# Attention and expert layer in one kernel: preparation of expert group 0, the gate broadcasts, a variance chain and eight normalisations placed elsewhere

**Trace summary.** The page is one execution under the profiler, slowest core; times in us unless marked ns, Lnnn a source line. Parts: engine busy times, 40 slices in busy tenths (PEclk is TensorE's granted clock), DMA queues, the critical chain, the costliest instruction groups (busy, mean ns, idle before and its releaser), DMA issues.

```text
span 735.1 us, 22079 instructions
## 1 busy us (share of the span) xinstructions
PE 697.7 (95%) x5988; PEld 427.8 (58%) x5988; DVE 601.9 (82%) x1547; ACT 541.3 (74%) x1931; POOL 586.8 (80%) x873
## 2 busy tenths in 40 slices
PE   5898999998999999999889998999999999999997
PEld 4666777776677777667544443444444444444443
DVE  7899999998899988999778897776777766777753
ACT  5698999999899999999745545555655555655553
POOL 3568988889988878887568877888888888888885
PEclk9899999999999999999999999999999999999999
DMA  9422222222222222222557878988889987889973
GB/s 348 152 63 56 70 61 71 65 66 58 66 67 67 66 64 68 58 61 68 144 117 173 185 176 200 225 198 197 193 205 214 231 206 183 199 201 212 238 190 92
DMA packets 69696, 102.37 MB, mean 139 GB/s; under 512 B 16896, under 2 KB 52096, under 8 KB 69120
## 3 DMA queue, kind: packets, MB, share of 16 engines
q1 hardware_dynamic: 68624, 96.99, 54.2%
q10 hardware_dynamic: 1008, 4.59, 1.5%
HBM read 96.31 MB, written 5.24 MB: 138 GB/s over the span
## 4 chain that ended last, share of the span: by engine, by line
PE 62%; ACT 15%; DVE 11%; issue 6%; POOL 2%; DMA 2%; ACTq 0%; POOLq 0%; DVEq 0%; SPq 0%
ACT soft L671 9%; PE ps L570 7%; PE ps L572 7%; PE ps L571 7%; PE ps L586 7%; PE ps L588 7%; PE ps L587 7%; PE ps L454 3%; PE ps L377 2%; PE ps L433 2%; ACT xn L684 2%; PE ps L410 2%; DMA mask_in<-in_mask 2%; PE ps L423 2%; PE ps L389 2%
## 5 line engine op out<-in xcount | busy, mean ns | idle before, releaser
L1284 POOL TENSOR_TENSOR hid_lo<-hid,hid_hi 128x512 f16<-128x512 f32 x256 | 293.1, 1161 | 63.1 <-ACT hid_hi L770 50.5
L770 ACT CAST hid_hi<-hid 128x512 f16<-128x512 f32 x256 | 156.9, 618 | 155.7 <-DVE hid L1108 155.6
L1108 DVE SCALAR_TENSOR_TENSOR hid<-ps,gates_wide 128x512 f32<-128x512 f32 x256 | 175.9, 688 | 92.9 <-PE ps L572 66.7
L671 ACT ACTIVATE soft<-ps,negmax 128x77 f32<-128x77 f32 x512 | 171.8, 425 | 17.2 <-DVE negmax L950 17.1
L671 ACT ACTIVATION_READ_ACCUMULATOR soft<-ps,negmax 128x1 f32 x512 | 143.3, 304 | 0.0
L1233 POOL TENSOR_TENSOR wmain<-soft,prob_g 128x512 f32<-128x512 f32 x64 | 76.1, 1190 | 47.4 <-ACT soft L671 46.9
L570 PE MATMUL ps<-x_hi,keys_hi 128*128 128x512 f16 x256 | 97.0, 379 | 0.9 <-DVE x_all L962 0.9
L586 PE MATMUL ps<-hid_hi,values_hi 128*128 128x512 f16 x256 | 97.0, 379 | 0.7 <-ACT hid_hi L770 0.4
L588 PE MATMUL ps<-hid_lo,values_hi 128*128 128x512 f16 x256 | 97.0, 379 | 0.0
L587 PE MATMUL ps<-hid_hi,values_lo 128*128 128x512 f16 x256 | 97.0, 379 | 0.0
L572 PE MATMUL ps<-x_hi,keys_lo 128*128 128x512 f16 x256 | 97.0, 379 | 0.0
(11 more groups left out here) (175 smaller groups left out, 1534.5 us busy)
## 6 DMA issues: line engine op xcount, KB each, us to landing
gates_wide<-gates_dram SPq DMA_DIRECT2D x256, 256.0 KB, 7.4
mask_in<-in_mask SPq DMA_DIRECT2D x64, 128.0 KB, 2.1
ctxT<-in_ctx SPq DMA_DIRECT2D x64, 102.5 KB, 2.0
probT<-in_fsideT SPq DMA_DIRECT2D x64, 64.0 KB, 2.0
out<-keys_raw SPq DMA_DIRECT2D x16, 256.0 KB, 7.9
prob_g<-in_fside SPq DMA_DIRECT2D x64, 38.5 KB, 1.8
x_all<-in_x SPq DMA_DIRECT2D x1, 1280.0 KB, 16.5
keys_raw<-in_keys ACTq DMA_DIRECT2D x1, 1024.0 KB, 10.8
```

Of the source, the lines that this page charges most:

```text
L671: v = act.activation(soft[:, p, h * KEYS:(h + 1) * KEYS], ps[:, bank_lg[r], (h - 4 * r) * KEYS:(h - 4 * r + 1) * KEYS], ACT.Exp, bias=negm ...
L770: act.copy(hid_hi[:, f % RING, :], hid[:, f % LAG, :]).then_inc(hhi_ready, 1)
L1108: dve.scalar_tensor_tensor(hid[:, f % LAG, :], ps[:, bank_u[f % UP], :], 0.0, gates_wide[:, f, :], ALU.max, ALU.mult).then_inc(hid_ready, 1)
L1284: pool.tensor_tensor(hid_lo[:, f % RING, :], hid[:, f % LAG, :], hid_hi[:, f % RING, :], ALU.subtract).then_inc(hlo_ready, 1)
```

**Starting point.**

| what | value |
| --- | --- |
| median of 3 executions | 736.98 us (736.68 to 737.8) |
| the profiled execution | 737.05 us, span 735.1 us |
| TensorE busy | 697.7 us, 95% |
| VectorE busy | 601.9 us, 82% |
| ScalarE busy | 541.3 us, 74% |
| GpSimd busy | 586.8 us, 80% |
| transfers | 102.37 MB, mean 139 GB/s |
| chain that ended last | TensorE 62%, ScalarE 15%, VectorE 11% |

**Reference program.**

```python
def reference(x, ctx, group_prob, mask, g_xattn, g_ffn, wq, bq, wk, bk, wv, bv, wo, bo, expert_sel, keys, values):
    # x 64x128x128, ctx 64x77x128, group_prob and mask 64x128x77; 16 heads of 8; 32 experts of 64, top 4
    q, k, v = split_heads(layernorm(x) @ wq + bq), split_heads(ctx @ wk + bk), split_heads(ctx @ wv + bv)
    logits = q @ k.T / sqrt(8) + (1.0 - mask) * -1e9
    attn = softmax(logits) * group_prob
    x = x + tanh(g_xattn) * (merge_heads(attn @ v) @ wo + bo)
    xt = layernorm(x).reshape(-1, 128)
    gates = sigmoid(xt @ expert_sel.T)
    gate_full = gates where among the 4 largest of the row, else 0
    scores = relu(einsum('nd,edf->nef', xt, keys)) * gate_full[:, :, None]
    return x + tanh(g_ffn) * einsum('nef,efv->nv', scores, values).reshape(64, 128, 128)
```

**Change tried.** It sets LAST from 44 to 40, so that all of the preparation of group 0 lies four steps earlier and steps 40 to 43 are written out too. SyncE stores the gates at its turn k = 54, issues the reloads of every turn first and then one broadcast pair a turn (k = 55 to 61), the eighth after them, and waits for the store only ahead of the first broadcast. The eight operations of the variance in group 2 are laid one a block over blocks 8 to 15, and the roots go to blocks 8 to 15 of group 3. The normalisation of groups 0 and 1 (eight operations of 128x128) moves from ScalarE to GpSimd. ScalarE and VectorE write out groups 3 and 4, which were in their loops.

```diff
-LAST = 44
+LAST = 40
 NORMED, TURNED, SELECTED, GATED, OUT = LAST, LAST + 4, LAST + 6, LAST + 7, LAST + 14
...
 (SyncE)
-            with sp.Fori(0, B // UNROLL - 1) as i:
+            with sp.Fori(0, (OUT - 2) // UNROLL) as i:
                 for j in range(UNROLL):
                     reload(i * UNROLL + j, j % 2, j)
...
             def keep(i, p):
                 sp.wait_ge(gates_copied, i + 1)
                 sp.dma_start(gates_dram[p].rearrange("e j n -> j e n"),
                              gates_all[:]).then_inc(gates_stored, 16)
-                sp.wait_ge(gates_stored, (i + 1) * 16)
             def widen(i, p, c):
+                if c == 0:
+                    sp.wait_ge(gates_stored, (i + 1) * 16)
...
-            keep(0, 0)
-            for k in range(B - UNROLL, B - 2):
-                widen(0, 0, k - B + UNROLL)
-                reload(k, k % 2, k % RING4, with_ctx=False)
-            for c in range(2, BLOCKS // CUT):
-                widen(0, 0, c)
+            for k in range(OUT - 2, B - 2):
+                if k == OUT:
+                    keep(0, 0)
+                reload(k, k % 2, k % RING4, with_ctx=k < B - RING4)
+                if k > OUT:
+                    widen(0, 0, k - OUT - 1)
+            widen(0, 0, BLOCKS // CUT - 1)
...
 (ScalarE, extra(t))
-                if t == NORMED:
-                    act.wait_ge(x1_ready, 2 * TILES)
-                if NORMED <= t < NORMED + TILES:
-                    v = normal(0, t - NORMED)
-                    if t == NORMED + TILES - 1:
-                        v.then_inc(x2_ready, 1)
-                if t == SELECTED + 2:
-                    act.wait_ge(xt_done, 1)
-                if SELECTED + 2 <= t < SELECTED + 2 + TILES:
-                    v = normal(1, t - SELECTED - 2)
-                    if t == SELECTED + 1 + TILES:
-                        v.then_inc(x2_ready, 1)
...
-            for i in range(3):
+            for i in range(4):
                 body(i, i % 2)
             act.wait_ge(norm_ready[5], 1)
-            with act.Fori(1, GROUPS // 2 - 2) as k:
+            body(4, 0)
+            with act.Fori(2, GROUPS // 2 - 2) as k:
...
 (VectorE)
+            def late_variance(k):   # k = 0..6: the seven operations of variance(5), one for each k
+                ...
+                if k == 7:
+                    root_guess(5)
+            def late_root(k):
+                if k in (0, 2, 4):
+                    root_square(5, k // 2)   # the first two operations of root_better(5, k // 2)
+                if k in (1, 3, 5):
+                    root_step(5, k // 2)     # the last two
+                if k == 7:
+                    offsets(5, 13)
...
                     if isinstance(i, int) and i == 2:
                         if f == 8:
                             dve.wait_ge(bn2_ready, B)
-                            variance(5)
-                        if f == 11:
-                            root_guess(5)
-                            root_better(5, 0)
-                        if f == 12:
-                            root_better(5, 1)
-                        if f == 13:
-                            root_better(5, 2)
-                            offsets(5, 13)
+                        late_variance(f - 8)
+                    if isinstance(i, int) and i == 3:
+                        late_root(f - 8)
...
-            with dve.Fori(1, GROUPS // 2 - 1) as k:
+            body(3, 1, 1)
+            body(4, 0, 1)
+            with dve.Fori(2, GROUPS // 2 - 1) as k:
...
 (GpSimd, extra(t))
+                if t == NORMED:
+                    pool.wait_ge(norm_ready[4], 1)
+                    pool.wait_ge(x1_ready, 2 * TILES)
+                if NORMED <= t < NORMED + TILES:
+                    normal(0, t - NORMED)
+                if t == SELECTED + 2:
+                    pool.wait_ge(xt_done, 1)
+                if SELECTED + 2 <= t < SELECTED + 2 + TILES:
+                    normal(1, t - SELECTED - 2)
...
+            def normal(i, j):
+                b = i * TILES + j
+                v = pool.tensor_scalar(x2[:, j, :], x_all[:, b, :], rstd2[:, b:b + 1], offset2[:, b:b + 1], ALU.mult, ALU.add)
+                if j == TILES - 1:
+                    v.then_inc(x2_ready, 1)
```

More of the change, by code:

```diff
@@ L889, in root_better, with root_square, root_step @@
                 between()
+            def root_square(n, k):
+                cut, ready = slice(NORM_CUTS[n], NORM_CUTS[n + 1]), rstd_ready[n]
+                var_eps, y, z = (norm_tmp[:, m, cut] for m in (4, 6, 7))
+                dve.wait_ge(ready, 4 * k + 1)
+                dve.tensor_tensor(z, y, y, ALU.mult).then_inc(ready, 1)
+                dve.wait_ge(ready, 4 * k + 2)
+                dve.tensor_tensor(z, z, var_eps, ALU.mult).then_inc(ready, 1)
+            def root_step(n, k):
+                cut, ready = slice(NORM_CUTS[n], NORM_CUTS[n + 1]), rstd_ready[n]
+                y, z = (norm_tmp[:, m, cut] for m in (6, 7))
+                dve.wait_ge(ready, 4 * k + 3)
+                dve.tensor_scalar(z, z, -0.5, 1.5, ALU.mult, ALU.add).then_inc(ready, 1)
+                dve.wait_ge(ready, 4 * k + 4)
+                dve.tensor_tensor(rstd_all[:, cut] if k == 2 else y, y, z, ALU.mult).then_inc(ready, 1)
             def rstd_first():
@@ L1115, in residual @@
                                   x_all[:, bass.ds(i * TILES, TILES), :], ALU.add).then_inc(y_ready, 1)
+            def late_variance(k):
+                cut, done = slice(NORM_CUTS[5], NORM_CUTS[6]), var_ready[5]
+                mean_sum, mean_diff, sq_sum, sq_diff, var_eps = (norm_tmp[:, n, cut] for n in range(5))
+                me, qe, mo, qo = (bn_all[:, cut, n] for n in (1, 2, 4, 5))
+                if k == 0:
+                    dve.tensor_tensor(mean_sum, me, mo, ALU.add).then_inc(done, 1)
+                if k == 1:
+                    dve.tensor_tensor(mean_diff, me, mo, ALU.subtract).then_inc(done, 1)
+                if k == 2:
+                    dve.tensor_tensor(sq_sum, qe, qo, ALU.add).then_inc(done, 1)
+                if k == 3:
+                    dve.wait_ge(done, 1)
+                    dve.tensor_scalar(mean_all[:, cut], mean_sum, 0.5, None, ALU.mult).then_inc(done, 1)
+                if k == 4:
+                    dve.wait_ge(done, 2)
+                    dve.scalar_tensor_tensor(sq_diff, mean_diff, 0.25, mean_diff, ALU.mult, ALU.mult).then_inc(done, 1)
+                if k == 5:
+                    dve.wait_ge(done, 5)
+                    dve.scalar_tensor_tensor(var_eps, sq_sum, 1.0 / D, sq_diff, ALU.mult, ALU.add).then_inc(done, 1)
+                if k == 6:
+                    dve.wait_ge(done, 6)
+                    dve.tensor_scalar(var_eps, var_eps, EPS, None, ALU.add).then_inc(done, 1)
+                if k == 7:
[7 more added lines that the diff above has]
+                    offsets(5, 13)
             def body(i, p, uses):
```

**Predicted.** The end was taken to be set by the mask wait at the hand-over, VectorE's variance chain in group 2 and ScalarE's normalisations: -3.3 - 1 - 2.8 - 2.5 + 0.8 = -8.8 us, so 728.2 us, range 725.0 to 732.5.

**Effect.** New time over old: 0.9898, so faster.

The changed kernel takes 729.94 us (median, 729.36 to 730.38) against 736.86 us before: ratio 0.9898, 95% interval 0.9885 to 0.9910. That is 6.9 us less, inside the forecast range of 725.0 to 732.5 us, 1.7 us above the point of 728.2 us. The profiled executions have spans of 728.3 and 735.1 us.

The account below looks back on a forecast made before the run.

Parts of the forecast that it names:

- The chain: VectorE's variance operations in group 2 delay the gated relu and idle TensorE; one operation a block gives -2.8 us.
- The hand-over: Attention to group 0: mask reloads ahead of broadcasts end TensorE's mask wait, -3.3 us, and about -1 us of clock.
- The term of the clock: TensorE at the mask wait before group 0: granted clock of 0.91 recovers, about -1 us.
- Four steps sooner change nothing: Preparation of group 0, moved four steps earlier: by itself no change in time.
- The normalisations: Steady steps: eight operations leave ScalarE, which sets the pace, for GpSimd; -2.5 us, with +0.8 us possible on GpSimd.
- The 0.8 us that I added for GpSimd: Steps where the last weight blocks are split too: normalisations on GpSimd may cost +0.8 us.
- The case against: GpSimd leads, adding 3.7 us; mask standstill moves to the store's step; roots refill group 3: about 739 us; slower 0.03.

**Why the prediction was right, and where its terms were off.**

The forecast was 728.2 us (725.0 to 732.5), faster; measured were 729.94 us against 736.86. The main cause of the gain is the variance and root chain of VectorE in expert group 2. Laid out one or two operations a block (with groups 3 and 4 written out for it, and nothing else changed), it took the kernel before from 737.48 to 734.08 us, and in the traces the stretch from block 8 of group 2 to group 5 went from 58.82 to 55.11 us, 3.7 us, with the same 55.11 in the changed kernel. Put back alone into the changed kernel, which kept the groups written out, it cost 4.8 us. The other 3.1 us were gained before group 0 began. They are what is left of more: with the preparation at its old place, and all else as changed, group 0 started 5.5 us sooner than before, of which the order on SyncE alone gave 2.8 us, and laying the preparation four steps sooner gave 2.4 us of the 5.5 back.

**The chain, forecast 2.8 us: right in mechanism, too small.** I counted the idle time of TensorE in one stretch of 5 us (2.85 us) as the whole; 0.43 us more lay in the 5 us ahead of it, and the stretch as a whole lost 3.7 us. I named the delayed gated relu (hid) as what TensorE lacked. The wait of 2.9 us was for x_lo of group 4, which VectorE makes behind those hid operations, so it is the same delay one link further on. In two kernels that kept the chain 1.2 to 1.7 us more went in granted clock: 0.71 and 0.66 in the 5 us in which the standstill ended, where the kernel before had 1.00. In windows of 0.5 us the clock of these two reads 0.50, the 1.2 GHz level, for a part of that time and otherwise 1.00, 2.4 GHz. What makes the chain dear is that its operations, of 40 columns, take 0.18 to 0.28 us each with GpSimd idle and up to 1.14 us beside a GpSimd operation, ending when that ends; six of the 21 were slow. The Trainium skill, page "SBUF — State Buffer", section "Who interferes with whom", says that a VectorE instruction with two SBUF inputs contends with a GpSimd instruction that reads SBUF, and that the pair of ports is held for a whole instruction. By that rule, the trace agrees: 1.09 us against 0.19 us for the same operation. The sentence on two inputs does not cover the operations with one, of which two took 1.11 and 1.14 us as well. With one operation a block the hid operations of blocks 8 to 15 start 1.23 to 1.36 us apart, close to the 1.30 us that TensorE takes for a block; with the chain whole, 3.2 us lay between those of blocks 8 and 9 and 3.5 us between those of blocks 11 and 12.

**The hand-over, forecast 4.3 us: the step that failed.** I wrote that with the reloads ahead of the broadcasts the wait for a mask should go. One wait of 5.6 us went, and five came that sum up to 9.1 us. The order within a turn was right, but the broadcast of a turn stands ahead of the mask of the next turn, which is issued straight behind it and is needed within a step. SyncE spends 1.1 us on issuing the pair first, and then the mask lands in up to 5.3 us instead of 2.1. With the mask issued ahead of the broadcast of the same turn, all else equal, masks landed in 2.2 us, the waits fell to 0.6 us, and the kernel took 726.25 us. So of what I forecast for the hand-over the changed kernel got 3.1 less 2.0 for the normalisations, 1.1 us (by the profiled executions), and lost 3.0 us behind the broadcasts (group 0 started 3.0 us sooner with the masks ahead of them). The term of the clock was right in kind: 1.00 in that stretch after the change, 0.91 before, and 0.81 in another kernel with the old hand-over. It was small: I took the 10 us from 350 us alone, and the 10 us behind them read 0.92 in the kernel before, so 1.7 us were lost there and not 1. The Trainium skill, page "DMA: Bandwidth & Descriptors", section "Queues, rings and completion order", says that each of the 16 DMA engines takes the descriptors of one issuing engine's row in ring order. The trace agrees in so far as a 128 KB mask behind two transfers of 256 KB from the same issuer took 4.70 us and alone 2.1.

**Four steps sooner change nothing, I wrote: wrong.** They cost 2.4 us. With that one constant back at its old value the kernel took 727.56 us. Sooner means that seven broadcasts fall into steps that still reload masks, instead of three; nothing waited for the broadcasts even when five were sent after the last reload. So the head start bought nothing and put more masks behind a broadcast. It costs only in that order: with the masks ahead of the broadcasts the kernel with the sooner preparation took 726.25 us.

**The normalisations, forecast 1.7 us net: right within what was measured.** Back on ScalarE the kernel took 731.17 us, 1.2 us more by the medians and 2.0 between the profiled executions. The 0.8 us that I added for GpSimd are 0.5 us: the step behind the last normalisation took 6.38 us with them on GpSimd and 5.88 us with them on ScalarE. In the other steps the term doesn't show: the longest of them, by the spacing of the rsum operations in the timelines, was 6.70 us before and is 6.72 us after, four steps sooner. GpSimd took 457 ns for each, as its additions of that size suggested.

**The case against** (GpSimd leading with 3.7 us, the standstill moved, the roots refilling group 3) came true in one part only, the mask wait. The roots did not refill group 3: TensorE waits for nothing there, and the stretch is 55.11 us.

So that the sum came near is in part luck, because two errors offset each other: -3.7 instead of -2.8 for the chain, and -1.1 instead of -4.3 for the hand-over, with -2.0 instead of -1.7 for the normalisations: -6.8 us by the traces against the forecast of -8.8.

**What to carry to other kernels.**

Where one engine issues both bulk transfers and small loads that a pipeline needs within a step, what counts is what is issued shortly ahead of the small load, across the turns of the loop as well: here the same transfers in another order within the turn were worth 3.7 us. Doing preparation sooner is no gain by itself if nothing waited for it; it may put its transfers where they hurt, as here, where going back to the later place, which was still in time, was worth 2.4 us. And a serial chain of small VectorE operations beside a busy GpSimd is to be priced by the GpSimd operation that it meets (0.7 to 1.1 us for six of the 21 here) and not by its own 0.2 us alone; spread one or two a block it held nothing up.

**What the runs showed of the hardware that I had not expected.**

- The loss of granted clock behind a standstill of TensorE differs between executions. At the hand-over two kernels with the same code up to that point had 0.91 and 0.81 behind a wait of 3.3 to 3.6 us, and it moved the start of group 0 by 1.3 us. Behind the same 2.9 us of wait in group 2 the clock read 1.00 in one kernel, 0.71 and 0.66 in two others that differ from it in the attention phase. The kernel with the old chain put back spread from 733.16 to 737.75 us over ten executions, the changed kernel from 729.36 to 730.38 us over four. That a change that removes a standstill also removes the spread is not shown: the kernel before, with both standstills, stayed within 736.68 to 737.8 us in its four. What decides whether the clock falls was not tried.
- The slow VectorE operations were slow by the GpSimd operation beside them and not by size: 40 columns took 1.10 us, and hid, with 512 columns and one operand in PSUM, stayed at 0.67 to 0.69 us beside the same GpSimd operations.
